# A sequential scan on eight cores: other steps for the expert values, the gates and the logits that run beside it

### What does this kernel compute?

```python
def step(buf, q_i):                       # 448 steps, one after the other
    ki = jnp.concatenate([buf, jnp.zeros((B, 1, D))], axis=1)     # the last 64 values and a zero
    scores = jnp.einsum('bwd,d->bw', q_i[:, None, :] * ki, w2_w) + w2_b[0]
    alpha = jax.nn.softmax(scores, axis=1)
    v_i = jnp.einsum('bwd,bw->bd', ki, alpha)
    return jnp.concatenate([buf[:, 1:, :], v_i[:, None, :]], axis=1), v_i
...
def _gate(x, Wsel):
    s = jax.nn.sigmoid(jnp.einsum('bsd,hed->bhse', x, Wsel))
    _, idx = jax.lax.top_k(s, K)          # K = 2 of E = 8
    return s * jax.nn.one_hot(idx, E, dtype=s.dtype).sum(-2)
...
gv = _gate(x, Wsel_v)
v = jnp.einsum('bsd,bhse,hedp->bhsp', x, gv, Wv)
```

### What was edited?

Six halves of expert values per tile were made in steps 2, 4, 5, 7, 11 and 13, and are now made in steps 2, 5, 7, 9, 11 and 13, with the banks in the matching order. The last part of choosing the gates (`known_gates`) moves on GpSimd from ahead of the products of the means to behind them. The logits, the gate functions and the four searches for the largest are at other steps, and so is the second part of the first queries and keys in the last tile.

```diff
--- before.py
+++ after.py
@@ -70,18 +70,18 @@
 HALVES_AT = (2, 5, 6, 7, 10, 12, 13, 15)
 
 
-HALF_VALUES = ((2, 3, 5, 1), (4, 6, 6, 6), (5, 5, 7, 6), (7, 3, 9, 3), (11, 2, 13, 6), (13, 3, 15, 2))
+HALF_VALUES = ((2, 3, 5, 1), (5, 5, 7, 6), (7, 6, 9, 6), (9, 3, 11, 3), (11, 2, 13, 6), (13, 3, 15, 2))
 OLD_MEANS_AT = 8
-VT_BANK_HALF, SCORES_BANK_HALF, MEANS_BANK_HALF = 1, 4, 2
+VT_BANK_HALF, SCORES_BANK_HALF, MEANS_BANK_HALF = 2, 4, 1
 
 SPLITS = {**{FIRST + k: {q: 4 * k + q for q in range(4)} for k in range(4)}, FIRST + 4: {2: 16, 3: 17},
           FIRST + 5: {1: 18, 2: 19}, FIRST + 6: {2: 20}}
 
 V_TRANSPOSE, V_EXP, V_LOG, V_SIGMOID, X1_STATS, X1_MOMENTS = (0, 2), (0, 5), (0, 7), (0, 9), (0, 12), (0, 13)
 X2_STATS, X2_MOMENTS, X2_TRANSPOSE, XT_COPY = (1, 4), (1, 5), (1, 11), (1, 13)
-LOGITS, GATE_EXP, GATE_LOG, GATE_SIGMOID = (2, 2), (2, 5), (2, 7), (2, 9)
-LARGEST_AT = ((2, 11), (2, 15), (3, 3), (3, 8))
-FIRST_PAIR_AT = (8, 10)
+LOGITS, GATE_EXP, GATE_LOG, GATE_SIGMOID = (2, 4), (2, 6), (2, 9), (2, 13)
+LARGEST_AT = ((2, 14), (3, 1), (3, 5), (3, 9))
+FIRST_PAIR_AT = (8, 14)
 
 UNITS_FROM, VALUES_TO = 3, TILES_OF_TOKENS
 
@@ -550,7 +550,6 @@
                         hold_gates(t)
                     elif j == 3:
                         second_candidates(t)
-                        known_gates(t)
                     elif j > UNITS_FROM:
                         known_values(t, 2 * (j - UNITS_FROM - 1))
                 for q, c in SPLITS.get(m, {}).items():
@@ -573,6 +572,8 @@
                     elif j == 2:
                         first_candidates(t)
                         without_first(t)
+                    elif j == 3:
+                        known_gates(t)
                     elif j > UNITS_FROM:
                         known_values(t, 2 * (j - UNITS_FROM - 1) + 1)
 
```

### Where does the old version spend its time?

One profiled execution on the slowest core, in us unless ns is written; L12 is line 12 of the kernel. 1 busy time (PEld: TensorE's weight loads), 2 busy tenths in 40 slices (PEclk: granted clock), 3 DMA queues, 4 the chain that ended last, 5 costly groups with the idle time before them and its releaser, 6 DMA issues.

```text
span 716.9 us, 18174 instructions; the slowest of 8 cores (715.7 to 716.9 us)
## 1 busy us (share of the span) xinstructions
PE 595.7 (83%) x3991; PEld 476.3 (66%) x3991; DVE 646.7 (90%) x5456; ACT 514.7 (72%) x2194; POOL 311.8 (43%) x590
## 2 busy tenths in 40 slices
PE   4466567898986789997678999679999999999996
PEld 2343444666654466665446666558999999999986
DVE  2899999999999999999999999779888888888866
ACT  2788888788887778888777887445676676675742
POOL 1454463756663366666336665515214214225001
PEclk9999999999999999999999999979999999999998
DMA  5122218000000000000000000000000000000000
GB/s 108 35 73 74 61 31 250 1 3 2 1 2 2 2 1 2 2 2 2 1 1 2 2 3 2 1 1 1 2 1 1 2 1 1 1 2 1 2 2 16
DMA packets 5819, 12.53 MB, mean 17 GB/s; under 512 B 976, under 2 KB 2640, under 8 KB 5584
## 3 DMA queue, kind: packets, MB, share of 16 engines
q1 hardware_dynamic: 5712, 11.37, 5.8%
HBM read 11.10 MB, written 0.26 MB: 16 GB/s over the span
## 4 chain that ended last, share of the span: by engine, by line
DVE 45%; PE 45%; POOL 3%; issue 3%; ACT 2%; DMA 1%; POOLq 0%; DVEq 0%; ACTq 0%
PE bank L1278 9%; DVE terms L1008 8%; PE bank L1581 8%; DVE terms L975 7%; PE bank L1391 7%; DVE bank L985 7%; PE bank L1608 6%; DVE k_scores L1000 6%; DVE terms L988 5%; DVE terms L995 4%; PE bank L1371 3%; DVE coeffs L1013 3%; PE bank L1621 2%; PE bank L1622 2%; PE bank L1439 2%
## 5 line engine op out<-in xcount | busy, mean ns | idle before, releaser
L1371 PE MATMUL bank<-base_scores,raw 32*32 32x31 f32 (+15 forms) x896 | 131.3, 231 | 88.7 <-DVE raw L995 69.8
L1371 PEld LDWEIGHTS bank<-base_scores,raw 32*32 32x32 f32 x896 | 79.1, 135 | 162.8 <-DVE raw L995 142.3
L713 ACT ACTIVATE bank<-k_scores,shift 32x32 f32<-32x32 f32 x448 | 139.9, 312 | 50.5 <-DVE k_scores L1000 38.2
L722 ACT ACTIVATE k_scores<-bank,coeffs 32x31 f32<-32x31 f32 (+1 forms) x448 | 121.8, 272 | 24.6 <-PE bank L1371 17.3
L1008 DVE CUSTOM_DVE_ANT_0 terms<-k_scores,bank 32x32 f32<-32x32 f32 x446 | 113.8, 255 | 4.8 <-ACT k_scores L722 1.2
L1000 DVE SCALAR_TENSOR_TENSOR k_scores<-bank,score,shift 32x1 f32<-32x1 f32 x447 | 91.0, 204 | 0.0
L975 DVE CUSTOM_DVE_ANT_0 terms<-k_scores,bank 32x32 f32<-32x32 f32 x447 | 88.7, 199 | 0.2
L988 DVE CUSTOM_DVE_ANT_0 terms<-k_scores,bank 32x32 f32<-32x32 f32 x447 | 80.2, 179 | 0.0
L450 POOL TENSOR_TENSOR vm<-vm 128x256 f32<-128x256 f32 (+1 forms) x32 | 19.1, 598 | 132.8 <-DVE vm L1111 131.5
L995 DVE CUSTOM_DVE_ANT_0 terms<-coeffs,bank 32x32 f32<-32x32 f32 x448 | 76.3, 170 | 0.0
L864 ACT COPY pT<-bank 128x512 f32<-128x512 f32 x64 | 37.5, 585 | 53.5 <-PE bank L1278 53.2
(11 more groups left out here) (254 smaller groups left out, 1725.8 us busy)
## 6 DMA issues: line engine op xcount, KB each, us to landing
wraw<-in_wsplit SPq DMA_DIRECT2D x21, 256.0 KB, 2.7
wo<-in_wo SPq DMA_DIRECT2D x1, 4096.0 KB, 16.2
rows<-in_rows SPq DMA_DIRECT2D x1, 320.0 KB, 6.8
xs<-in_x SPq DMA_DIRECT2D x1, 256.0 KB, 3.0
w<-in_w SPq DMA_DIRECT2D x1, 256.0 KB, 8.6
out<-probs SPq DMA_DIRECT2D x2, 128.0 KB, 1.9
attn_rows<-in_attn_rows SPq DMA_DIRECT2D x1, 128.0 KB, 5.2
wsel<-in_wsel SPq DMA_DIRECT2D x1, 128.0 KB, 5.3
```

What stands on the lines that cost most here:

```text
L713: nc.scalar.activation(by_slot(e_row[n % 2]), row(m, u), ACT.Exp, bias=shift[:, n % 2:n % 2 + 1], scale=-1.0, accum_out=z_row[n % 2]).then ...
L722: nc.scalar.activation(key_block(m)[:, u, after(u):], column_bank[:, 0:ROWS - after(u)], ACT.Identity, scale=coeffs[:, m % 2, 1, c:c + 1]) ...
L1371: nc.tensor.matmul(column_bank[:, 0:ROWS - after(u)], raw[:, n % 4, 0:1].to_broadcast([KEYS, KEYS]), base_scores[:, m % 2, after(u):ROWS], ...
```

### How long did it take before?

| | |
|---|---|
| time, median of 3 | 719.39 us (719.15 to 719.57) |
| the profiled execution: time, span of its slowest core | 718.73 us, 716.9 us |
| scan | roughly the first 450 us of the span |
| VectorE busy, 266 to 320 us | 52.91 of 54 us |
| TensorE busy, 266 to 320 us | 49.09 of 54 us |
| ScalarE busy, 266 to 320 us | 44.08 of 54 us |
| GpSimd busy, 266 to 320 us | 34.26 of 54 us |
| granted TensorE clock, 25 to 426 us | 1.00 |

### What did the forecast say?

VectorE's serial scan chain of 448 steps was taken to set the time. 719.4 us, plus 2.2 for step 9 in eleven tiles, less 0.4 for the gates, gave 721.2 us, range 718.3 to 723.2.

### Did it help?

Change in run time: +0.96%.

The changed kernel took 726.54 us (median; 719.48 us before in the same comparison): 1.0096 of the time before, 95% interval 1.0073 to 1.0119. The change made it about 7 us slower. One execution of each kernel (746.08 us after, 738.94 us before) was disturbed and is left out of the ratio.

A forecast was written before the change was run, and what follows sets the result against it.

The forecast's parts named there:

- The two halves in neighbouring steps: Scan, last four tiles of each group of eight: two halves begun 0.2 us late cost 0.37 us, which the change removes.
- Step 9 holds TensorE: TensorE in step 9: column product and half 1.17 us, old means' product 0.53 us, together 1.70 us.
- the strongest way to a faster kernel: Step 9: old means' product hides behind the half; 713.5 us, or some 717 if half hides; faster overall given 0.2.
- VectorE waits about 0.45 us for the late column: Column of step 10 comes 0.75 us late; VectorE waits about 0.45 us, plus 0.05 for the products of step 8.
- That is the whole price of step 9 but for 0.07 us: New waits per tile from the half in step 9 come to 0.57 us in place of 0.37.
- the main term of the sum: Eleven tiles with the half in step 9 each lose 0.20 us more than before: +2.2 us.
- Some 0.07 us more in steps 12 to 15: VectorE waits some 0.07 us more in steps 12 to 15, where halves and the scores stand closely.
- The last tile has no old means: Last tile lacks the old means' product, so the 0.20 us is counted for eleven tiles, not twelve.
- The gates behind the products of the means: Three tiles lose TensorE's 0.53 us waits, at most -1.5 us; later GpSimd search and step 9 return most: -0.4 us.
- Logits at another step: Moving the logits to another step changes the time by nothing.

### Why was the prediction right in its direction and wrong in its size?

**The main cause of the loss** is the half of expert values in step 9 of each tile. It meets one of the three products of the old means there, and in eleven tiles a stall of 0.95 us in step 11 stands where two stalls of 0.40 us in sum had stood in steps 6 and 7. VectorE, whose serial chain sets the time of the scan, waits twice there, one wait behind the other: 0.43 us for TensorE's late column, and 0.44 us for the exponential that opens step 12, which stands on ScalarE behind the copy of the old means and the copy of a half. These eleven tiles became 6.09 us longer (171.34 to 177.43 us), of 7.1 us in the whole scan. With the new table of halves alone, and the gates as before, the kernel took 725.28 us, against 718.94 us before in the same comparison; with the gates alone 718.77 us.

Point by point:

- *The two halves in neighbouring steps cost 0.37 us per tile, and the change takes that away.* Right: 0.40 us by the starts of the steps, and none after.
- *Step 9 holds TensorE 1.17 us for column and half and 0.53 us for the product of the old means.* Right: 1.70 us was forecast and measured. The guess that the product might hide behind the half, the strongest way to a faster kernel, did not come true at all.
- *VectorE waits about 0.45 us for the late column, 0.05 us more for step 8.* Right as far as it goes: from one start of the instruction that reads the column (L1009) to the next 1.44 us passed (283.68 to 285.12), 0.49 us more than in a step without a wait; the trace shows 0.43 us of it as idle time.
- *That is the whole price of step 9 but for 0.07 us; 0.57 us in place of 0.37.* This is the step that failed. It followed one chain only, from TensorE's column over its scaling on ScalarE to VectorE. ScalarE carries a second one: the exponential that opens step 12. It had its input at the usual time, but stood in ScalarE's program behind the scaled column of step 10, the copy of the old means, which waits for a third product that is also late, and the copy of the half that the new table had put into step 11. That gives 0.95 us, not 0.50 us. With the two copies moved behind the exponential, 0.44 us was left in step 11 and the kernel took 720.49 us, 6 us less than the changed one. With the product of step 9 left out instead, 0.41 us was left and it took 718.72 us. With both it took 714.33 us, and nothing was left. So the main term of the sum was mis-sized: 11 x 0.20 = 2.2 us were forecast, 11 x 0.55 = 6.1 us were measured.
- *Some 0.07 us more in steps 12 to 15.* None of it came: in the eleven tiles these four steps take 3.79 us together, 0.01 us less than before. The stall of 0.95 us gave TensorE time to catch up: its weight load for the column of step 12 waits 0.34 us for VectorE.
- *The last tile has no old means, so the term has eleven tiles.* Right for the new stall, but this twelfth tile loses its 0.37 us of the old one, and the sum left that out. It became 0.42 us shorter.
- *The gates behind the products of the means free three waits of 0.53 us, most of it given back by a later search on GpSimd and the collision of step 9; -0.4 us in all.* This term missed too. The waits, in the fourth tile of each group of eight (j = 3), went: steps 14 and 15, which had cost VectorE 0.49 us beyond two undelayed steps, take 0.95 us each. With the gates, logits and searches moved and the table of halves as before, the kernel showed no measurable difference (ratio 0.9989, interval 0.9970 to 1.0009), and the three tiles took 0.19 us less. Two of them became 0.26 and 0.24 us shorter, and what was given back there was given back by VectorE, not GpSimd: the change puts one more search into each, an instruction on VectorE's own chain that costs some 0.26 us. The first became 0.31 us longer. Together with the new table, however, the three tiles became 1.60 us longer. The stall of step 11 recurs in them with 0.67 to 0.77 us. The first of them has 1.07 us of the 1.60: the trace shows GpSimd there with a split of weights of 1.26 us between the search, which now ends later, and the norm of the old softmax, and TensorE waiting 1.29 us for that norm ahead of a half. That reading of the first tile was not tried by a run of its own.
- *Logits at another step: nothing.* The sum is right, and that is luck: the three tiles with j = 2 took 47.63 us before and 47.67 us after, although one search of some 0.26 us had left each of them. In step 13 of each of them VectorE now idles 0.22 us for the exponential that opens the next step; in the trace of the second it stands on ScalarE behind the copy of a half (0.34 us) and the last part of the gate function (0.41 us). With the gates moved and the old table of halves this wait is 0.21 us. It is of the same kind as the one in step 11.
- *The range of 718.3 to 723.2 us* left out the second wait in the eleven tiles and the 1.60 us of the three, and so ended some 2.5 us below the lowest time measured, 725.69 us.

The weight loads of TensorE in the scan also bear out a rule of the Trainium skill, "TensorE: Matmul & The Clock Gate", section "LDWEIGHTS (loading the stationary operand)": a load's time goes by its columns, not by its rows. In the trace the two loads of the old means' product, 16 rows and 128 columns each, took 0.50 us, and the two of a column product, 32 rows and 32 columns each, 0.18 us. This fits what so small a product as that of the means costs in step 9: 0.53 us, where a whole half of expert values costs 0.94 us.

### What carries over to other kernels?

When work is moved between the steps of a serial loop, add up each engine's program for the step it goes to and the one after it, not only that of the engine that computes it: the copy that empties its bank moves too, and on an engine that takes instructions in order it may stand ahead of the one that opens the next step. Two waits can stand one behind the other in the same step, and their costs then add: here each repair alone gave back 4.4 to 5.8 us in eleven tiles, and the two together 9.6 us. The one that is read first in the trace need not be the whole price. Where an engine's idle time on the page is ended by two different releasers, as VectorE's 6.9 us ahead of the column's reader and 7.8 us ahead of the reciprocal were here, price both before calling one the cause. An instruction that moves to another tile costs its time there, too: count such moves tile by tile.

### What did the runs show that was not expected?

A stall need not be the time by which the late thing is late. TensorE's column was 0.75 us behind (1.70 us less one step), VectorE stood 0.49 us longer for it, and 0.46 us more (0.95 in all) for an instruction on ScalarE that does not use the column. The kernel with both edits, at 714.33 us, is below the one before (ratio 0.9932). But it leaves out a product of 0.53 us in each of 27 tiles, and with it a third of the old means' sum, so it does not compute what the reference does; how much of the gain remains with that product in another step was not measured.
